# Moving the layer-norm statistics, rows, broadcast and application to other steps of the first FFN loop

**Trace summary.** One profiled execution on the slowest core, in us unless ns is written; L12 is line 12 of the kernel. 1 busy time (PEld: TensorE's weight loads), 2 busy tenths in 40 slices (PEclk: granted clock), 3 DMA queues, 4 the chain that ended last, 5 costly groups with the idle time before them and its releaser, 6 DMA issues.

```text
span 1938.8 us, 32565 instructions; the slowest of 8 cores (1928.7 to 1938.8 us)
## 1 busy us (share of the span) xinstructions
PE 1623.4 (84%) x12000; PEld 1139.4 (59%) x12000; DVE 606.8 (31%) x1295; ACT 485.4 (25%) x1033; POOL 117.5 (6%) x218
## 2 busy tenths in 40 slices
PE   0000699999999479999999999999999999999998
PEld 0000244444444247677777777777767777777787
DVE  0000433333330353423334334243343332423400
ACT  0000123233333122413324223132141232322321
POOL 1000000000000010101101101011010010110100
PEclk9999799999999679899999998999989989999899
DMA  9999321122000312452533534425245343362353
GB/s 151 161 131 110 53 35 37 39 44 44 22 22 22 120 44 88 142 184 103 172 109 121 197 119 142 148 106 205 88 142 185 112 162 120 112 212 102 131 193 112
DMA packets 90007, 220.25 MB, mean 114 GB/s; under 512 B 4592, under 2 KB 70128, under 8 KB 72192
## 3 DMA queue, kind: packets, MB, share of 16 engines
q0 software_dynamic: 21072, 100.70, 22.3%
q1 hardware_dynamic: 68784, 117.48, 18.1%
HBM read 226.58 MB, written 33.55 MB: 134 GB/s over the span
## 4 chain that ended last, share of the span: by engine, by line
PE 61%; DVE 3%; issue 1%; ACT 1%; DMA 0%; DVEq 0%; SPq 0%; ACTq 0%
PE PB L670 23%; PE PB L704 23%; PE PB L600 8%; PE PB L532 2%; PE PB L548 2%; PE PB L550 1%; PE PB L510 1%; PE PB L454 1%; PE PB L505 1%; DMA qb<-qsc 0%; DVE outb L712 0%; DVE rloB L432 0%; ACT m L423 0%; DVE var L427 0%; DVE nloB L436 0%
## 5 line engine op out<-in xcount | busy, mean ns | idle before, releaser
L670 PE MATMUL PB<-ln,w_sb 128*128 128x256 bf16 x4096 | 481.9, 281 | 0.4 <-ACT hT L680 0.2
L704 PE MATMUL PB<-hT,w2t 128*128 128x256 bf16 x4096 | 449.7, 273 | 3.1 <-ACT hT L680 2.2
L670 PEld LDWEIGHTS PB<-ln,w_sb 128*128 128x128 bf16 x4096 | 383.8, 100 | 92.9 <-issue 4.5
L704 PEld LDWEIGHTS PB<-hT,w2t 128*128 128x128 bf16 x4096 | 399.6, 98 | 53.3 <-issue 7.2
L680 ACT ACTIVATE hT<-PB,b1c_sb 128x256 bf16<-128x256 f32 x512 | 240.8, 473 | 320.2 <-PE PB L670 319.4
L332 PE MATMUL PAkv<-wqkv_sb,lnx 128*128 128x512 bf16 x1024 | 225.5, 383 | 0.0
L712 DVE SCALAR_TENSOR_TENSOR outb<-PB,b2c_sb,x 128x256 f32<-128x256 f32 x128 | 61.9, 483 | 389.3 <-PE PB L704 389.3
L234 PE MATMUL PAst<-xa,ones 128*1 128x512 bf16 x64 | 18.5, 441 | 192.4 <-DMA xa<-xT 192.4
L332 PEld LDWEIGHTS PAkv<-wqkv_sb,lnx 128*128 128x128 bf16 x1024 | 100.3, 98 | 127.1 <-issue 9.8
L562 ACT ACTIVATE zbcs<-PB 128x256 f32<-128x256 f32 x128 | 49.0, 383 | 469.2 <-PE PB L550 467.7
L600 PE MATMUL PB<-attnT,wproj_sb 128*128 128x256 bf16 x1024 | 149.2, 320 | 0.0
(11 more groups left out here) (92 smaller groups left out, 932.8 us busy)
## 6 DMA issues: line engine op xcount, KB each, us to landing
w2t<-w2bf SPq DMA_DIRECT2D x64, 1024.0 KB, 7.3
w2t<-w2bf POOLq DMA_DIRECT2D x64, 1024.0 KB, 5.8
x<-xT SPq DMA_DIRECT2D x16, 1024.0 KB, 9.5
outT<-outb SPq DMA_DIRECT2D x16, 1024.0 KB, 5.4
w_sb<-w POOLq DMA_DIRECT2D x1, 8192.0 KB, 93.0
w2bf<-w2r POOLq DMA_DIRECT2D x8, 1024.0 KB, 145.0
xa<-xT POOLq DMA_DIRECT2D x8, 1024.0 KB, 10.3
qsc<-qout SPq DMA_DIRECT2D x64, 128.0 KB, 1.9
```

What stands on the lines that cost most here:

```text
L670: f1_mm = nc.tensor.matmul(PB[w % 2][:, 0:NB], w1_sb[:, c, w * 128:(w + 1) * 128], ln2[:, bb % 2, c, :], start=(c == 0), stop=(c == CK - 1))
L704: f2_mm = nc.tensor.matmul(PB[2 + d % 2][:, 0:NB], w2t[:, d % 4, w, :], hT[:, w, :], start=(w == 0), stop=(w == WK - 1))
```

**Timings so far.**

- time, median of 3 runs: 1944.88 us (1938.66 to 1946.63)
- the profiled execution's own time: 1939.89 us
- its span, slowest core: 1938.8 us
- PE busy: 1623.4 us (84%)
- DVE busy: 606.8 us (31%)
- ACT busy: 485.4 us (25%)
- mean granted TensorE clock, 8 cores: 0.935 to 0.941

**Reference program.**

```python
x = x + _L0_attn_ref(_layernorm(x), w_qkv, w_proj, b_proj)
x = x + _L0_ffn_ref(_layernorm(x), w1, b1, w2, b2)

def _L0_attn_ref(x, w_qkv, w_proj, b_proj):      # linear attention
    q, k, v = split(x @ w_qkv.T); q = relu(q); k = relu(k)
    z = 1.0 / (einsum('bhd,bhdn->bhn', k.sum(-1), q) + eps)
    context = einsum('bhdn,bhen->bhde', v, k)
    out = einsum('bhde,bhen->bhdn', context, q) * z[:, :, None, :]
    return out.transpose(0, 3, 1, 2).reshape(B, N, C) @ w_proj.T + b_proj

def _L0_ffn_ref(x, w1, b1, w2, b2):
    return relu(x @ w1 + b1) @ w2 + b2
```

**Change tried.** Four groups of instructions of block b are emitted after other steps w of the first FFN loop of block b-1: the statistics matmuls after step 9 (11 before), the row arithmetic after step 11 (13), the broadcast matmuls after step 19 (15), the application after step 21 (17). The instructions themselves are the same.

```diff
                         if b < NBB:
-                            if w == 11:
+                            if w == 9:
                                 emit_statsB(b)
-                            elif w == 13:
+                            elif w == 11:
                                 emit_rows(b)
-                            elif w == 15:
+                            elif w == 19:
                                 emit_bcast2(b)
-                            elif w == 17:
+                            elif w == 21:
                                 for k in range(CK):
                                     emit_pass2(b, k)
```

**Effect.** The edit saved 2.9% of the run time.

The change took the kernel from 1943.23 us (median of 8 runs, 1938.66 to 1946.91) to 1886.27 us (median of 8, 1882.54 to 1888.69); the ratio is 0.9706, 95% interval 0.9691 to 0.9721. The profiled execution took 1885.54 us of its own, with a span of 1884.4 us on its slowest core, core 6.

A forecast was written before the change was run, and what follows sets the result against it. It took TensorE to bound the kernel where the change acts, its matmuls back to back except for the broadcast waits. The terms 36 + 28 - 9 = 55 us gave 1890 us, 8 times in 10 within 1877 to 1918.

The forecast's parts named there:

- The wait goes: 36 us: First FFN loop: ten steps between statistics and broadcast hide the row chain, removing 15 broadcast waits of 2.43 us, 36 us.
- The clock comes back: 28 us: The 16 steps behind the wait: without the idle stretch most of the lower clock's cost returns, 15 x 1.9 = 28 us.
- The 1.9 us a block of the forecast: Expected clock gain per block in the 16 steps behind the wait, which took 16.11 us against 14.0 at full clock.
- A new wait for ScalarE: 9 us lost: First FFN loop: row operations delay ScalarE's eviction of steps 14 and 15, so matmuls wait for the bank, 15 x 0.6 us.
- The rest has room: Squares, casts, weight loads and the application (about 8 us, with ten steps and the second loop behind it) have room.
- 1890 us: Predicted time of the whole kernel after the change, from a summed gain of 55 us.
- The way to no gain: Eviction delay and statistics drop the clock every block, bank hand-over costs 2.4 us; about 1943 us; chance of same 0.04.

**Why the prediction was right.**

The main cause: the broadcast of the row statistics stood only four steps (3.7 us) behind the statistics, while the row arithmetic between them takes 6.1 us from the last statistics matmul to the first broadcast matmul. TensorE therefore stood idle for 2.42 us in each of 15 blocks, and its granted clock, which has two levels in these traces, 0.50 and 1.00, fell to the lower one for a while behind each idle stretch. With ten steps between them both are gone. The first FFN loop went from 34.9 to 31.5 us a block, 50 us over 15 blocks, of the 57 us that the medians differ by (1943.23 to 1886.27 us). Point by point:

- *The wait goes: 36 us.* Right. The waits of the broadcast fell from 42.2 us in total to 5.7 us, and the 5.7 us belong to block 0, which did not change. For the wait it is the distance that counts and not the place: with only the broadcast moved back, or only the statistics moved forward, the time was that of the full change (ratios 0.9699 and 0.9701 to before, against 0.9706); with all four groups moved two steps forward at the old distance the wait stayed at 42.5 us.
- *The clock comes back: 28 us.* Right in its cause, a little too large. When the idle stretch was filled with spare matmuls, so that the broadcast came no earlier, the clock stayed at 1.00 and the 16 steps behind it took 14.45 us instead of 16.11 us. That is 1.66 us a block, 25 us. The 1.9 us a block of the forecast came from setting 16.11 us against 16 steps at 0.88 us; but the 16 steps take 14.45 us even at full clock, since they hold a pause of the weight loads of 0.37 us that is not the clock's. Over the 8 cores of each profile, the clock fell behind the broadcast in 119 of 120 blocks before, and in none of 480 in the four profiles without the idle stretch (the full change, either half of it, and the spare matmuls in its place).
- *A new wait for ScalarE: 9 us lost.* Right: 9.3 us, 15 times 0.62 us. Three row operations stand ahead of the evictions of two steps on ScalarE, and the bank comes free late. Before, this lay hidden in the idle stretch.
- *The rest has room.* Right. The rows were ready 4 us before the broadcast wanted them, and the second loop shows no new wait. But the room ahead of the statistics got less: with the statistics alone moved forward, some cores waited for the casts that feed them (21 times, 5.4 us in all, on the worst core). No core of the full change's profile did.
- *What the sum left out.* By these terms the loop gains 36.5 + 25 - 9.3 = 52 us, and 50 us were measured. On the slowest core of the profiles another 7 us came from attention and projection of the 14 blocks from the third on (203 to 197 us), which the change does not touch and the forecast did not name; about 3 us were lost ahead of these blocks. So 1890 us came close partly by luck: an oversized clock term and a missing one lie on opposite sides, and the size of the missing one hangs on the core (in the same execution these blocks took from 185 us on core 5 to 197 us on core 6).
- *The way to no gain*, a fresh fall of the clock in every block set off by the statistics and the late eviction, did not occur: the clock read 1.00 from the statistics to the end of the loop.

The attention stage has a clock account of its own. Before, it ran into a fall of the clock in nearly every block (0.80 in attention and 0.75 in projection in a typical one, 14.5 us together); without one it takes 12.1 us. Moving the whole layer norm two steps forward, with the wait untouched, took the stage to 12.7 us a block and the kernel to 0.9844 of its time. Adding 1.75 us of spare matmuls a block ahead of the stage, with the layer norm in its old place, also took it to 12.7 us, and the kernel's time did not change (ratio 1.0002) although 26 us of work had been added. So when the stage begins matters to it, wherever the layer norm stands; in both runs 1.75 us more lay between the idle stretch and the stage. That distance is not all of it: with no idle stretch the stage took 14.1 us after the change and 13.3 us with spare matmuls in place of the idle stretch. What times the fall was not settled: the runs show only that the stage's length shifts from block to block for the same instructions. The Trainium skill ("TensorE: Matmul & The Clock Gate", Part 1) says that the gate switches between two rates, half and full, on an activity window that runs free of the kernel, so that where a transition falls depends on where the matmuls happen to land. The trace agrees on the first as far as a stretch can be read (1.00, and 0.50 in a stretch of 1.2 us behind the wait in the run with the layer norm two steps forward); the shift from block to block (12.0 to 14.6 us on the slowest core after the change) agrees with the second, and no run here proves it.

**What to carry to other kernels.**

Where a small serial chain on other engines is laced into a matmul stream, count its length from the last matmul that feeds it to the first that needs it, waits between engines included, and put at least as many matmuls between the two; three placements with enough of them, ten, eight and six steps, took the same time here (ratios 0.9699 to 0.9706). Check as well that what feeds the chain is ready where you put it: the statistics, moved forward, waited for their casts on some cores. An idle stretch of TensorE can cost nearly as much again behind its end (here 25 us beside 36 us), so look at the granted clock after each wait and not only at the wait. And when a change moves the time of a stage that it does not touch, read that stage's clock before giving the change the credit: 1.75 us more of matmuls between the idle stretch and the stage went with 25 us less in the stage here, on the slowest core.

**What the runs showed of the hardware that was not expected.**

The same idle stretch does not always lower the clock. Over the 8 cores of each profile it fell behind the wait in 119 of 120 blocks before, in 78 with the layer norm two steps forward, and in 82 with spare matmuls behind the broadcast. In the run with the layer norm two steps forward, the wait before the broadcast was 2.41 us on core 6 and the clock stayed at 1.00 behind it in this block (the windows before, in and behind the idle stretch):

```profile
802.70:806.30 3.60, 3.60 (x33) 2.90 (x32) 1.83 (x5) 1.92 (x5) 0.00 (x0) 1.00 0.56 232
806.30:808.80 2.50, 0.09 (x1) 0.03 (x1) 1.62 (x5) 0.92 (x3) 0.00 (x0) 1.00 0.00 0
808.80:813.00 4.20, 4.20 (x38) 3.35 (x39) 2.81 (x7) 1.42 (x3) 0.00 (x0) 1.00 0.00 0
```

while on core 1 of the same execution, behind a wait of 2.42 us, it fell:

```profile
1113.10:1117.00 3.90, 3.86 (x25) 2.92 (x26) 2.53 (x6) 0.95 (x2) 0.00 (x0) 0.72 0.00 0
1117.00:1118.20 1.20, 1.20 (x8) 0.83 (x7) 0.94 (x3) 0.19 (x1) 0.00 (x0) 0.50 0.00 0
```

And the clock also falls with no idle stretch ahead: in attention, where TensorE issues matmul after matmul (5.0 us busy of 5.2 us), among them the zbc matmuls with 16 rows, it fell to a mean of 0.80 and stayed low into the projection (0.75). Whether the 16-row matmuls bring that about was not tried. After the change this differs from core to core of one execution: all run the 16 loops in 502.3 to 503.2 us, but attention and projection of the 14 blocks from the third on took 185 us on core 5 and 197 us on core 6, and the spans are 1861.5 and 1884.4 us. Before, the spans lay within 1928.7 and 1938.8 us.
